# One block for the scan and the experts, early expert weights, a small tile table, and the shared down product by token

### What does this kernel compute?

```python
def block(x):
    x = layernorm(x + mamba(x))          # in-projection, conv of 4 taps, scan over 1024 steps, gate, rmsnorm, out-projection
    return layernorm(x + ffn(x))

def ffn(x):
    shared = (silu_and_mul(x @ shared_gate_up_w.T) @ shared_down_w.T) * sigmoid(x @ sgate_w.T)
    w, ids = top_k(softmax(x @ gate_w.T), 4)
    for e in range(16):
        coef = sum(where(ids == e, w, 0), -1)
        acc += (silu_and_mul(x @ w13[e].T) @ w2[e].T) * coef[:, None]
    return shared + acc
```

### Which lines change?

- The two blocks become one: every engine goes from its part of the scan to its part of the experts without a meeting. The waits that stood at the end of the scan are now where their results are used.
- `raw` and `uTb` of the scan share memory with the experts' load buffers, and the first three experts' weights are loaded from scan step 28 on.
- The expert of each tile is found with tiles on partitions (128 x 2) and is then spread to all partitions by a product with ones; before it was found for 144 tiles on every partition at once. There is one tile less (143).
- VectorE makes the low part of the down weights too, up to expert 10; GpSimd makes those from 11 on. The region paddings are issued together, after the load of expert 3.
- The shared down product runs per token chunk (128 tokens, six parts of the hidden width), not in two halves of the hidden width for pairs; so the product with zeros that opened the bank is gone, and `hf` has two buffers.
- The gate logits take four matmuls where they took six; VectorE adds the two halves.
- On VectorE the shared add and the dt work stand later in the step.

```diff
@@ build
-        mamba(nc, kept, ...)
-        experts(nc, kept, up, down)
+        scan = mamba(nc, kept, ...)
+        rows = experts(nc, kept, up, down)
+        with nc.Block() as block:
+            @block.sync
+            def _(sp):
+                scan.sync(sp, rows.first_loads)
+                rows.sync(sp)
...
+            @block.vector
+            def _(dve):
+                scan.vector(dve)
+                rows.vector(dve)
         combine(nc, kept, out)
@@ mamba, sync
+                if n == NC - QB:
+                    sp.wait_ge(dt_read, BATCH)
+                    sp.wait_ge(ulo_ready, BLOCKS)
+                    sp.wait_ge(conv_made, BLOCKS * NG)
+                    first_loads(sp)
@@ mamba, tensor
-                def slices_down(p, part):
-                    if part == 0:
-                        until(pe, acc_ready, 2 * p)
-                        pe.matmul(PO[:], zero[:], win[0:1, 0, 0, 0:2 * DM], start=True, stop=False)
-                    last = FG // 2 * (part + 1) - 1
-                    pe.wait_ge(h_ready, p * FG + last + 1)
-                    for i in range(2):
-                        for f in range(FG // 2 * part, last + 1):
-                            n = P if f < FULL else REST
-                            mm = pe.matmul(PO[:, at(i, DM)], hf[0:n, f, at(i)], sdn[0:n, f], start=False, stop=f == FULL and i == 1)
-                    mm.then_inc(dn_half, 1)
+            def go_down(m):
+                p, i = m // 2, m % 2
+                pe.wait_ge(h_ready, (p + 1) * FG)
+                until(pe, acc_ready, m)
+                for f in range(FG):
+                    n = P if f < FULL else REST
+                    mm = pe.matmul(PO[:, at(i, DM)], hf[0:n, p % 2, f, at(i)], sdn[0:n, f], start=f == 0, stop=f == FG - 1)
+                mm.then_inc(dn_made, 1)
...
-                    product(PX[:, 0:GATES], lambda a, d: x1T[:, m // 2 % 2, a, d, at(m % 2)],
-                            lambda a, d: gw[:, a, d]).then_inc(lg_made, 1)
+                for d in range(KD):
+                    pe.matmul(PX[:, 0:2 * GATES].rearrange("p (a e) -> p a e", a=2), x1T[:, m // 2 % 2, 0, d, at(m % 2)], gw[:, :, d],
+                              start=d == 0, stop=False)
+                for d in range(KD):
+                    mm = pe.matmul(PX[:, 0:GATES], x1T[:, m // 2 % 2, 1, d, at(m % 2)], gw[:, 0, d], start=False, stop=d == KD - 1)
@@ mamba, vector: a step's order
-                    if n < NC and b + 1 < BATCH and c == 3:
-                        dt_values(b + 1)
-                    (softplus at c == 4, softplus_end at c == 5)
...
-                    if n % 2 and 0 <= (n - 5) // 2 < PAIRS:
-                        add_shared((n - 5) // 2)
...
                         dve.tensor_tensor(yg[:], y1[:], zs[:], ALU.mult).then_inc(yg_ready, 1)
+                if 0 <= n - 5:
+                    add_shared(n - 5)
+                if n < NC and b + 1 < BATCH and c == 3:
+                    dt_values(b + 1)
...
                             dve.tensor_tensor(state[:], PD[1][:], state[:], ALU.add).then_inc(state_ready, 1)
+                (softplus at c == 4, softplus_end at c == 5)
@@ experts, sync
+            for e in range(STAGE, NE):
+                sp.wait_ge(lo13_ready, e - STAGE + 1)
+                sp.wait_ge(lo2_ready, e - STAGE + 1)
+                load(sp, e)
+                if e == STAGE:
+                    ... (all 16 region paddings)
             sp.wait_ge(table_ready, 2)
@@ experts, gpsimd
-                pool.iota(tile_no[:], [[1, TILES]], base=0, channel_multiplier=0,
-                prime(pool, kept, scattered)
-                for e in range(NE):
+            prime(pool, kept, scattered)
+            pool.wait_ge(kept.place_ready, 1)
+            pool.iota(tile_no[:], [[P, 2]], base=0, channel_multiplier=1,
+            pool.memset(ones_e[:], 1.0).then_inc(nums, 1)
+            for e in range(BY_POOL, NE):
@@ experts, tensor
-                        return pe.matmul(out, x[:, a, j * P:(j + 1) * P], we[0:rows, b, bass.ds(at_col + j * width, width)], **flags)
+                    return pe.matmul(out, x[:, a, j * P:(j + 1) * P], we[0:rows].rearrange("p e a n -> p (e a n)")[:, bass.ds(at_col + (b * W + j * width), width)], **flags)
@@ experts, vector
+            lo_weights(range(0, STAGE))
             (cnt, cnti, cnti, tiles)
+            dve.wait_ge(nums, 2)
             (ends, jump)
-            (past, expert, past, jumped on 128 x 144 x 16, two experts' lo_weights between each)
+            (past, found, past, jumped on 128 x 2 x 16)
+            for i in range(2):
+                for j, n in enumerate((P, NE)):
+                    dve.tensor_scalar(spread[:, i, j * P:j * P + n], kept.ident[:, 0:n], found[:, i, j:j + 1], None, ALU.mult).then_inc(spread_ready, 1)
+            lo_weights(range(STAGE, STAGE + 1))
+            dve.wait_ge(spread_made, 1)
+            (table and expert from the bank)
+            lo_weights(range(STAGE + 1, NE))
```

More of the change, by code:

```diff
@@ L108, with __init__ @@
 class Kept:
-    def __init__(self, x_rows, sums, spare, ident, ones, half, padrow, iota_e, reg0, place, banks):
+    def __init__(self, x_rows, sums, spare, ident, ones, half, padrow, iota_e, reg0, place, x1, sloti, acc, banks, sem):
         self.x_rows, self.sums, self.spare = x_rows, sums, spare
         self.ident, self.ones, self.half, self.padrow, self.iota_e = ident, ones, half, padrow, iota_e
-        self.reg0, self.place, self.banks = reg0, place, banks
+        self.reg0, self.place, self.banks, self.sem = reg0, place, banks, sem
+        self.x1, self.sloti, self.acc = x1, sloti, acc
+        self.place_ready = sem("place_ready")
+        self.scattered = [sem(f"scattered{j}") for j in range(2 * QB)]
+        self.acc_out = [sem("acc_out0"), sem("acc_out1")]
+        self.padded = sem("padded")
+class Programs:
+    def __init__(self, sync, gpsimd, tensor, scalar, vector, first_loads=None):
+        self.first_loads, self.sync, self.gpsimd, self.tensor, self.scalar, self.vector = first_loads, sync, gpsimd, tensor, scalar, vector
 def bc(ap, where, shape):
@@ L139, in build, with _ @@
             place=keep("place", [P, NE]),
+            x1=keep("x1", [P, 2 * QB, XW]),
+            sloti=keep("sloti", [P, 2 * QB, TOPK], I32),
+            acc=keep("acc", [P, 2, DM]),
+            sem=lambda name: whole.enter_context(nc.semaphore(name)),
             banks=[whole.enter_context(nc.psum_tensor(f"bank{i}", [P, 512], F32)) for i in range(8)],
         )
-        mamba(nc, kept, uT, u, w_in, conv_w, conv_b, dt_bias, a_log, d_skip, norm_w, w_out, gate, up, down)
-        experts(nc, kept, up, down)
+        scan = mamba(nc, kept, uT, u, w_in, conv_w, conv_b, dt_bias, a_log, d_skip, norm_w, w_out, gate, up, down)
+        rows = experts(nc, kept, up, down)
[4 more added lines that the diff above has]
+                rows.sync(sp)
+            @block.gpsimd
+            def _(pool):
+                scan.gpsimd(pool)
+                rows.gpsimd(pool)
+            @block.tensor
+            def _(pe):
+                scan.tensor(pe)
+                rows.tensor(pe)
+            @block.scalar
+            def _(act):
+                scan.scalar(act)
+                rows.scalar(act)
+            @block.vector
+            def _(dve):
+                scan.vector(dve)
+                rows.vector(dve)
         combine(nc, kept, out)
@@ new lines, in gpsimd, with scatter @@
+        def gpsimd(pool):
+            pool.memset(ident[:], 0.0).then_inc(pool_own, 1)
+            pool.memset(incl[:], 1.0).then_inc(pool_own, 1)
+            pool.memset(later[:], 1.0).then_inc(pool_own, 1)
+            pool.memset(before[:], 1.0).then_inc(pool_own, 1)
+            pool.memset(ones[:], 1.0).then_inc(consts, 1)
+            pool.memset(half[:], -0.5).then_inc(consts, 1)
+            pool.memset(kept.padrow[:], 0.0).then_inc(pool_own, 1)
+            pool.iota(kept.iota_e[:], [[1, NE]], base=0, channel_multiplier=0,
+                      allow_small_or_imprecise_dtypes=True).then_inc(consts, 1)
+            pool.iota(tok_p[:], [[0, 1]], base=0, channel_multiplier=1,
+                      allow_small_or_imprecise_dtypes=True).then_inc(consts, 1)
+            pool.wait_ge(pool_own, POOL_BASE)
+            pool.memset(kept.padrow[:, DM + TOPK:DM + 2 * TOPK], -1.0).then_inc(consts, 1)
+            pool.iota(kept.padrow[:, YROW:XW], [[0, 1]], base=NC * P, channel_multiplier=1,
+                      allow_small_or_imprecise_dtypes=True).then_inc(consts, 1)
+            pool.affine_select(out=ident[:], in_=ident[:], compare_op=ALU.not_equal, fill=1.0, base=0,
+                               pattern=[[-1, P]], channel_multiplier=1).then_inc(consts, 1)
+            pool.affine_select(out=incl[:], in_=incl[:], compare_op=ALU.is_ge, fill=0.0, base=0,
+                               pattern=[[1, P]], channel_multiplier=-1).then_inc(consts, 1)
```

(231 more changed lines are left out.)

1516 lines of the change are left out of this document (644 added, 872 removed).

### What did one profiled run look like?

The page is one execution under the profiler, slowest core; times in us unless marked ns, Lnnn a source line. Parts: engine busy times, 40 slices in busy tenths (PEclk is TensorE's granted clock), DMA queues, the critical chain, the costliest instruction groups (busy, mean ns, idle before and its releaser), DMA issues. The chain is left out here.

```text
span 1220.2 us, 20342 instructions
## 1 busy us (share of the span) xinstructions
PE 1003.6 (82%) x6000; PEld 851.4 (70%) x6000; DVE 757.1 (62%) x2186; ACT 598.5 (49%) x1344; POOL 577.2 (47%) x508
## 2 busy tenths in 40 slices
PE   5389999999999999999999973019999999999800
PEld 4267777778777877777778762009999999999700
DVE  4457778677777677786776541544555555555456
ACT  3446456454446454564553330245555555555414
POOL 0022224453545355454544454344666666666612
PEclk8579999999999999999998886558999999999955
DMA  5000530211112101110111022675777777767585
GB/s 172 24 22 10 190 121 29 67 50 36 37 38 67 54 31 46 36 50 29 49 41 45 23 81 84 190 210 90 119 118 122 117 123 116 120 119 119 78 332 221
DMA packets 84722, 110.54 MB, mean 91 GB/s; under 512 B 12105, under 2 KB 70665, under 8 KB 84489
## 3 DMA queue, kind: packets, MB, share of 16 engines
q0 software_dynamic: 26976, 36.26, 17.9%
q1 hardware_dynamic: 56489, 68.78, 17.5%
q10 hardware_dynamic: 1152, 4.19, 0.8%
HBM read 53.21 MB, written 55.72 MB: 89 GB/s over the span
## 5 line engine op out<-in xcount | busy, mean ns | idle before, releaser
L1339 POOL DMA_INDIRECT sums<-yo,y_row x144 | 223.8, 1554 | 115.1 <-DMA sums<-yo,y_row 58.5
L1354 PE MATMUL bank<-we,xT 128*128 x864 | 180.9, 345 | 1.7 <-ACT xT L1409 1.6
L536 POOL DMA_INDIRECT x_rows<-x,sloti x128 | 136.3, 1065 | 45.3 <-issue 29.4
L1354 PEld LDWEIGHTS bank<-we,xT 128*128 128x128 f32 x864 | 138.6, 190 | 15.6 <-issue 3.3
L1506 DVE TENSOR_TENSOR hbe<-gse,bank 128x176 f32<-128x176 f32 x144 | 48.6, 338 | 154.4 <-ACT gse L1420 154.4
L1354 PE MATMUL bank<-we,hTe 88*128 x864 | 137.9, 295 | 0.0
L578 PE MATMUL bank<-x1T,sup 128*128 128x256 f32 x704 | 125.4, 302 | 3.4 <-DVE hf L1063 3.4
L1367 PE MATMUL bank<-ident,xr 128*128 128x128 f32 x288 | 56.0, 277 | 75.6 <-DMA xr<-x_rows 75.6
L565 POOL TENSOR_TENSOR rstd<-vare,half 128x1 f32<-128x1 f32 x32 | 17.9, 560 | 208.3 <-DVE vare L1189 208.3
L814 ACT ACTIVATE gs<-bank 128x256 f32<-128x256 f32 x80 | 30.7, 383 | 167.7 <-PE bank L580 167.7
L1354 PEld LDWEIGHTS bank<-we,hTe 88*128 88x128 f32 x864 | 112.1, 190 | 0.1
(11 more groups left out here) (214 smaller groups left out, 2291.8 us busy)
## 6 DMA issues: line engine op xcount, KB each, us to landing
xr<-x_rows SPq DMA_DIRECT2D x144, 132.5 KB, 2.5
ys<-sums SPq DMA_DIRECT2D x24, 512.0 KB, 10.3
sums<-padrow SPq DMA_DIRECT2D x2, 4096.0 KB, 15.4
raw_e<-in_up SPq DMA_DIRECT2D x16, 352.0 KB
uTb<-in_uT SPq DMA_DIRECT2D x8, 512.0 KB, 4.1
ut<-in_u SPq DMA_DIRECT2D x32, 128.0 KB, 2.1
sums<-acc SPq DMA_DIRECT2D x32, 128.0 KB
out_dram<-res_c ACTq DMA_DIRECT2D x8, 512.0 KB, 3.3
```

Source lines behind the costliest of these rows:

```text
L536: pool.indirect_dma_start(kept.x_rows, bass.IndirectOffsetOnAxis(ap=sloti[:, m % SLOTS, j:j + 1].bitcast(U32), axis=0), x1[:, m % SLOTS], ...
L1339: pool.indirect_dma_start(kept.sums[t % TABLES], bass.IndirectOffsetOnAxis(ap=y_row[:, r:r + 1].bitcast(U32), axis=0), yo[:, t % YO], None ...
L1354: return pe.matmul(out, x[:, a, j * P:(j + 1) * P], we[0:rows, b, bass.ds(at_col + j * width, width)], **flags)
```

### What were the times without the change?

| what | us |
|---|---|
| measured, median of 3 | 1223.81 |
| the profiled execution: its time / its span | 1221.9 / 1220.2 |
| last TensorE product of the scan starts | 740.46 |
| first TensorE instruction of the expert block | 819.46 |
| last down products of the expert tiles start | 1151.39 |
| TensorE, VectorE, ScalarE, GpSimd busy | 1003.6, 757.1, 598.5, 577.2 |

### What was expected?

It took TensorE as the scan's limit and the experts' staging as all on the path. 1223.8 - 22 (seam) - 2 (tile) - 14 (TensorE instructions) - 4 (VectorE order) = 1182 us; it predicted 1183, range 1170 to 1198.

### Did it help?

The edit saved 3.5% of the run time.

The kernel takes 1182.62 us (median of 4 runs, 1179.18 to 1185.98) against 1226.62 us before (median of 4): a ratio of 0.9645, with the interval from 0.9598 to 0.9693. The profiled execution has a span of 1184.2 us, where that of the kernel before had 1220.2.

A forecast was written before the change was run, and what follows sets the result against it.

The forecast's parts named there:

- The seam: Between the scan's last row scatters and the first expert product: staging beside the scatters takes 22 us off the path.
- the order on VectorE: In the scan, shared add and dt work behind yg: gives back 4 of TensorE's 14.1 us of waits for yg.
- The wait: Expert staging: VectorE stalls until about 766 for tile numbers GpSimd makes behind the scatters; loads 6 to 15 remain from about 770.
- the round of three loads: Expert staging: each round takes about 4.5 us of load and 2.3 of splitting, about 6.8; four rounds end near 797.
- The instructions taken off TensorE: In the scan, the zero product and two of six gate matmuls go: 0.2 + 0.25 us per step, 14 us over 32.
- The tile less: In the expert products, one tile less removes 2.3 us.
- The way to slower: Expert products' flattened four-axis view costs 0.04 us per matmul, 69 us in all, time 1251 us; slower by over 1%: 0.02.

### Why the prediction came out, and which of its terms did not

**Main cause.** Two parts of near size: the scan's steps are shorter, and the experts' staging runs beside the last row scatters. In the scan, moving the dt work and the shared add behind yg (the gated output, for which TensorE waits) on VectorE alone gave a ratio of 0.9912 (10.7 of 1220.12 us), the TensorE edits alone (no zero product, four gate matmuls for six, the down product by token) 0.9899 (12.3 us). The seam between scan and experts became 16.5 us shorter: from the first of the last row scatters to the first expert product, 78.15 us before and 61.66 after, and still 78.11 us in a kernel with the scan's edits alone. One tile less gave 2.1 us. Together 10.7 + 12.3 + 16.5 + 2.1 = 41.6 us; the measured ratio of 0.9645 is 43.5 us of 1226.62. In the two profiled executions the scan's part is 17.2 and the sum 36.0 us; there the kernel before took 1221.9 us, near the lowest of its times (1221.66 to 1229.46).

**The total was right, 1183 predicted and 1182.62 measured, but two terms missed in opposite directions.** The seam gave 5.5 us less than forecast and the order on VectorE 6.7 more, so it is luck that the total came out within 1 us.

- *The seam was to give 22 us; it gave 16.5.* The wait was right: VectorE stood still until the tile numbers came from behind the scatters, 1.9 us after their end, and expert 6's load, the first of the rounds, left 5.7 us after the end of the last scatter, where the prediction had 6. The mis-sized step is the round of three loads (the weights go through three buffers, and a buffer's next load waits for the split of the expert in it), put at 6.8 us. It took (785.51 - 753.36) / 4 = 8.0 us, from expert 6's load to the last split. The load time of 4.5 us had been read from the very first load of all, with none ahead of it; on the chain that set the end, the loads of experts 6, 9, 12 and 15, 4.6 to 5.9 us passed from issue to cast. From cast to the end of the split it took 2.4 us for the first two and 3.3 and 2.9 for the last two, where 2.3 had been assumed. Four rounds of 1.2 us too little are 5 us.
- *The paddings were not seen as a second gate.* The load of expert 4 left at 745.68, behind the 16 region paddings, and was cast at 755.93, over 10 us later. With the tile numbers made early and the paddings spread over the loads, the seam was 7.8 us shorter still and the kernel took 1175.3 us; what each of the two edits gives is not shown.
- *The order on VectorE was to give back 4 us; alone it gave 10.7.* Its interval is 6.7 to 14.8 us, and in the 16 steps of the traces that ran at a granted clock of 1.00 in every kernel compared it saved 9.5 us. The prediction took 4 of TensorE's 14.1 us of waits for yg, with no row for the 4. Those waits fell by 8.1 us, to 6.0, with the whole change, and to 7.1 with the order alone. The lines of the kernel before had it: in step 21 the softplus and the add filled most of 498.15 to 502.77 between the first part of y and yg, TensorE then waited 2.15 us for yg, and such dt work stands there in two or three steps of every sequence but the last.
- *The instructions taken off TensorE were to give 14 us; the edits alone gave 12.3.* The interval, 10.1 to 14.5 us, holds the 14. In the same 16 steps they saved 7.1 us, 0.44 a step, where the prediction had 0.45. It was not spread evenly: an ordinary step lost 0.2 us (19.98 to 19.76) and a step with dt work 0.8 (22.91 to 22.12). One step late in the scan fell from 23.11 to 18.84 us, but its granted clock was 0.90 before and 1.00 then, so that this is no measure of the instructions.
- *The tile less was to give 2.3 us; it gave 2.1.*
- *The way to slower did not come.* Its price of 0.04 us for each matmul stood in no row, and the flattened view of the expert weights costs nothing that shows: a tile took 330.73 / 144 = 2.30 us before and 328.62 / 143 = 2.30 after.
- *What the joined block brings:* with place (the copy that starts the experts' staging) held back until all scatters had landed the seam grew by 12.0 us, with the first three experts' weights loaded after the scan by 4.4 us. The staging beside the scatters is the larger part. The joined block may also take something back, which the prediction did not consider. On one chip three kernels with it took 1184.86 (the first three loads after the scan), 1191.19 (place held back) and 1175.3 us (tile numbers early, paddings spread), which is 8.1, 1.8 and 17.7 us less than the 1193.0 us with the scan's edits alone in two blocks; their shorter seams in the traces and the tile less would give 14.1, 6.5 and 26.4 us. Why they fall short by 5 to 9 us stays open. The traces have part of it at a lower granted clock in the scan (last section), and differences between such times are uncertain by several us.

### What carries over to other kernels?

In a recurrence read, step by step, what the engine does between the last input of the value that the next engine waits for and the value itself. Work of the next sequence that stands there is paid for even where that engine is a quarter idle: here the steps with it were 2.5 us shorter once it stood behind yg, while VectorE was busy for 226.4 of 300 us. When staging is pulled under an earlier phase, follow its first dependent load: a tiny instruction queued behind the earlier phase's DMA issues and a burst of writes ahead of the loads in the same queue kept the rounds back here, and without both the seam was 7.8 us shorter. Size a ring of loads by the time that a load takes among the others (4.6 to 5.9 us here), not by the first load's (4.5). Compare two traces step by step at the same granted clock before a difference is put down to an edit.

### What did the hardware show beside this?

The granted clock of TensorE falls in different steps in the traces of different kernels, and it moves the scan by several us. Step 25 took 23.50 us in the profile after and 20.59 us in that of the scan's edits alone, with the same TensorE work. The windows (us, TensorE busy, weight loads, VectorE, ScalarE, GpSimd, granted clock, DMA share, GB/s), first of after:

```profile
550.00:561.00 11.00, 11.00 (x53) 9.41 (x52) 4.84 (x27) 1.78 (x5) 1.44 (x3) 0.77 0.11 37
```

and the same part of the step with the scan's edits alone:

```profile
543.00:553.00 10.00, 10.00 (x59) 8.65 (x59) 5.92 (x30) 2.16 (x6) 2.19 (x4) 1.00 0.12 43
```

The engine was busy without a gap in both; a mean of 0.77 is a mix of the 2.4 and 1.2 GHz levels. It may not be chance alone: in step 25 the granted clock was 0.88 to 0.90 in all four kernels with the joined block (23.3 to 23.7 us) and 1.00 in all four with two blocks (20.6 to 22.0 us). There is one trace of each kernel, and why the clock falls there is not shown. So differences of a few us are read here from the seam, or from single steps at the same granted clock, and not from where the scan ends.

The four small softplus instructions of step 21 took 2.10 us in front of yg (L966) and 0.99 us behind it (L986). In front, GpSimd was adding to xD at the same time:

```profile
498.32 1.26 POOL L555 TENSOR_TENSOR xD<-y,xD 128x512 f32<-128x512 f32 x1
```

The Trainium skill's page "SBUF — State Buffer", section "SBUF: two separate sides", says that a VectorE instruction with two SBUF inputs and a GpSimd instruction that reads SBUF hold one port pair in turn, each for its whole length. The trace agrees: the group, whose instructions have two inputs in SBUF, is 1.11 us longer where it overlaps that 1.26 us instruction. After the change another VectorE instruction with two SBUF inputs stands beside GpSimd's add, and it takes 0.88 us where it took 0.17 before:

```profile
501.68 0.17 DVE L1027 TENSOR_TENSOR x<-ex,rz 128x16 f32<-128x16 f32 x1
```

```profile
489.08 1.26 POOL L581 TENSOR_TENSOR xD<-y,xD 128x512 f32<-128x512 f32 x1
...
489.50 0.88 DVE L1047 TENSOR_TENSOR x<-ex,rz 128x16 f32<-128x16 f32 x1
```

No run moved GpSimd's add alone, so the cause is argued from the overlaps. If it holds, the moved work took longer at its old place than it does by itself, and 0.71 us of that has passed to the instruction that now stands there.
